# Three pairs of PSUM banks in turn for scores and maxima, and the last feed-forward tile woven into the next attention

**Trace summary.** How to read it: one execution, slowest core, us unless ns; L and a number is a source line. 1 busy time by engine, 2 the same in 40 slices (tenths; PEclk the granted TensorE clock), 3 DMA queues, 4 the chain that set the end, 5 groups by cost and what they waited for, 6 DMA issues and landing times.

```text
span 1510.2 us, 17909 instructions
## 1 busy us (share of the span) xinstructions
PE 1176.4 (78%) x6538; PEld 755.9 (50%) x6538; DVE 898.4 (59%) x1535; ACT 639.0 (42%) x841; POOL 165.4 (11%) x233
## 2 busy tenths in 40 slices
PE   5367997789878997798878987799778987787552
PEld 4123764266525662476426662476326652475442
DVE  3765665567565675567446756567456654444797
ACT  1345235633564245523553256424552255435320
POOL 1700100010001000010001000100001000100454
PEclk9569998999999997999799998899799988898765
DMA  4920433041313141033304131214104230010422
GB/s 96 268 75 2 86 81 90 2 86 33 86 53 64 24 102 69 15 72 90 81 1 86 32 78 61 50 37 102 69 2 86 60 89 10 16 32 32 145 74 73
DMA packets 57845, 98.56 MB, mean 65 GB/s; under 512 B 9208, under 2 KB 27928, under 8 KB 57504
## 3 DMA queue, kind: packets, MB, share of 16 engines
q1 hardware_dynamic: 56000, 90.08, 24.2%
q0 software_dynamic: 1760, 7.34, 1.7%
HBM read 69.51 MB, written 27.30 MB: 64 GB/s over the span
## 4 chain that ended last, share of the span: by engine, by line
PE 54%; DVE 22%; DMA 9%; ACT 7%; issue 5%; SPq 2%; POOL 0%; POOLq 0%; ACTq 0%; DVEq 0%
PE psum L578 7%; DVE NM L1219 7%; PE psum L620 7%; PE psum L776 7%; PE psum L721 6%; PE psum L698 6%; DMA qk_parts<-QT 6%; PE psum L729 4%; PE psum L608 4%; PE psum L782 3%; SPq L1632 2%; PE psum L761 2%; PE psum L504 2%; DMA KS<-qk_parts 2%; PE psum L538 2%
## 5 line engine op out<-in xcount | busy, mean ns | idle before, releaser
L1219 DVE TENSOR_REDUCE NM<-psum 128x2 f32<-128x1024 f32 x256 | 311.5, 1221 | 165.2 <-PE psum L578 165.2
L961 ACT ACTIVATE PR<-psum 128x1024 f32<-128x1024 f32 x256 | 251.2, 1023 | 176.8 <-PE psum L608 175.7
L578 PE MATMUL psum<-KS,QS 48*128 48x512 f32 x512 | 140.5, 543 | 92.5 <-DVE NM L1219 73.2
L608 PE MATMUL psum<-QS,KS 50*128 50x512 f32 x512 | 127.8, 500 | 43.6 <-issue 26.5
L620 PE MATMUL psum<-PR,VA 128*32 128x512 f32 x1024 | 159.2, 698 | 0.3 <-ACT PR L961 0.3
L578 PEld LDWEIGHTS psum<-KS,QS 48*128 48x128 f32 x512 | 58.4, 212 | 190.8 <-DVE NM L1219 156.0
L608 PEld LDWEIGHTS psum<-QS,KS 50*128 50x128 f32 x512 | 60.2, 221 | 99.4 <-issue 53.8
L776 PE MATMUL psum<-WUP_high,Hh 128*128 128x512 f32 x256 | 110.0, 430 | 0.0
L995 ACT ACTIVATE SG<-psum 128x512 f32<-128x512 f32 x64 | 38.1, 595 | 159.2 <-PE psum L729 159.2
L776 PE MATMUL psum<-WUP_low,Hh 128*128 128x512 f32 x256 | 105.0, 410 | 0.0
L1524 POOL CAST NMp<-NM 128x16 fp32r<-128x16 f32 x32 | 10.5, 329 | 784.0 <-DVE NM L1219 784.0
(11 more groups left out here) (191 smaller groups left out, 2387.2 us busy)
## 6 DMA issues: line engine op xcount, KB each, us to landing
qk_parts<-QT SPq DMA_DIRECT2D x32, 512.0 KB, 5.3
HW<-in_hyper SPq DMA_DIRECT2D x32, 512.0 KB, 4.1
QS<-qk_parts SPq DMA_DIRECT2D x96, 128.0 KB, 4.3
KS<-qk_parts SPq DMA_DIRECT2D x96, 128.0 KB, 4.1
XA<-in_x SPq DMA_DIRECT2D x8, 512.0 KB, 5.0
X<-in_x SPq DMA_DIRECT2D x8, 512.0 KB, 4.0
mid<-X SPq DMA_DIRECT2D x8, 512.0 KB, 2.7
x<-mid SPq DMA_DIRECT2D x8, 512.0 KB, 4.3
```

Source lines behind the costliest of these rows:

```text
L578: pe.matmul(psum[:, k + e, :], QS[rows, pair, t * P:(t + 1) * P], KS[rows, pair, :], start=True, stop=True, tile_position=(HALF * e, 0)).t ...
L608: pe.matmul(psum[:, k + e, :], KS[rows, pair, kc * P:(kc + 1) * P], QS[rows, pair, :], start=True, stop=True, tile_position=(HALF * e, 0)) ...
L961: act.activation(PR[:, step % 2, 2 * i:2 * i + 2, :], psum[:, 4 + 2 * i:6 + 2 * i, :], ACT.Exp, scale=SOFTMAX_SCALE).then_inc(*exped.up(b, ...
L1219: dve.tensor_reduce(NM[:, g, t, 2 * i:2 * i + 2], psum[:, k:k + 2, :], AX.X, ALU.max, negate=True).then_inc(*max_reduced.up(b, (pair, t)))
```

**Timings so far.**

| | before |
|---|---|
| median of three runs | 1520.67 us |
| the profiled execution's own time | 1512.0 us |
| its span | 1510.2 us |
| TensorE (PE) busy | 1176.4 us, 78% |
| VectorE (DVE) busy | 898.4 us, 59% |
| ScalarE (ACT) busy | 639.0 us, 42% |
| chain that ended last: PE, DVE, DMA, ACT, issue | 54%, 22%, 9%, 7%, 5% |
| granted TensorE clock over the span | 0.88 |

**Task.**

```python
# block 0: adaptive RMSNorm, attention with 16 heads of 16, SwiGLU feed-forward
q, k, v = split(h @ W_q.T), split(h @ W_k.T), split(h @ W_v.T)
attn = softmax(scale * einsum('bnqd,bnkd->bnqk', q, k), axis=-1)
x = x + a_alpha * (merge(einsum('bnqk,bnkd->bnqd', attn, v)) @ W_o.T)
x = x + f_alpha * swiglu(ada_rmsnorm(x))
# block 1: GEGLU with quantized activations and ternary weights
val, gate = split(rmsnorm_scaled(x) @ up_w.T)          # FF = 1024 each
h = val * gelu(gate)
x = x + act_quant(h) @ weight_quant(down_w).T           # one scale per token
# block 2: adapter with generated weights; block 3: LayerNorm
```

**Patch.** Every score and every maximum takes the next of three pairs of banks (0, 4, 6), by a table; the maxima are made two in each of steps 0 to 7. The maxima rows of groups 2 and 3 are turned at steps 5 and 9 instead of 6 and 11. The group turn moves from the second to the third step of a group. The next batch's norm uses bank 2 alone for both halves, and its parts are put behind steps 8 to 14. The last tile of the second feed-forward is handed to the next batch: its quantization, turn and down product stand around steps 0 and 1 of the next attention and use bank 2, and HV, Q16 and QT16 are split in two so that each half lies in one half of PR; the first two steps' exponentials wait for the tile that lies there.

```diff
-UNITS = (2, 2, 1, 2, 2, 1, 2, 2, 1, 1)
-ROWS_AT = {6: 2, 11: 3}
+ROWS_AT = {5: 2, 9: 3}
+def attention_banks():
+    ring = itertools.cycle((0, 4, 6))
+    table = []
+    for step in range(HEADS):
+        some = step < HEADS - LEAD
+        score0, unit0 = next(ring), next(ring) if some else None
+        score1, unit1 = next(ring), next(ring) if some else None
+        table.append(((score0, score1), (unit0, unit1) if some else ()))
+    return table
+BANKS = attention_banks()
...
-def batch_order(f, b):
+def batch_order(f, b, tail):
     n = b + 1
     more = n < B
+    attn = f["attention"](b)
+    take(attn, 1)
+    take(tail, 2)
+    take(attn, 1)
+    run(tail)
     f["loads"](b)
-    attn = f["attention"](b)
-    take(attn, 10)
+    take(attn, LEAD - 2)
     nn = f["norm_next"](n) if more else idle(0)
-    alternate(6, (attn, 1), (nn, 1))
+    alternate(8, (attn, 1), (nn, 1))
     run(nn)
...
     take(hyp, 1)
-    take(l1, 2)
     run(lead)
-    run(l1)
+    take(l1, 1)
+    return l1
...
+            HV, Q16, QT16 = [], [], []
+            for i in range(2):
+                HV.append(sb(f"HV{i}", [P, FF], F32, s))
+                Q16.append(sb(f"Q16_{i}", [P, FF], BF16, s))
+                QT16.append(sb(f"QT16_{i}", [P, FC, P], BF16, s))
...
             def norm(b, kind, th):
-                return turned(b, kind, th, (th, th) if kind == "A" else (2 * th, 2 * th + 1))
+                return turned(b, kind, th, (2, 2) if kind == "A" else (2 * th, 2 * th + 1))
             def norm_next(n):
-                halves_ = [norm(n, "A", th) for th in range(2)]
-                for turn in range(5):
-                    next(halves_[0])
-                    if turn == 3:
-                        yield
-                    next(halves_[1])
+                first, second = (norm(n, "A", th) for th in range(2))
+                for flows in ((first, second), (first, second), (first,), (first,), (first, second), (second,), (second,)):
+                    for flow in flows:
+                        next(flow)
                     yield
...
                     scores(step, 0)
-                    if count:
-                        maxima(b, *next(later), 0)
+                    if some:
+                        maxima(b, *next(later), some[0])
                     scores(step, 1)
                     if step:
                         products(step - 1)
-                    if kc == 1 and g:
+                    if kc == 2 and g:
                         group_turned(g - 1, 2)
                     if step in ROWS_AT:
                         rows_turned(b, ROWS_AT[step], 2)
-                    if count > 1:
-                        maxima(b, *next(later), 0)
+                    if some:
+                        maxima(b, *next(later), some[1])
                     yield
...
                 def exps(step, i):
                     if i == 0 and step >= 2:
                         act.wait_ge(*mixed.at(b, step - 2))
+                    if step < 2 and b:
+                        t = TT - 2 + step
+                        act.wait_ge(*(q_made.at(b - 1, t) if i == 0 else down_done.at(b - 1, t)))
+                    k = BANKS[step][0][i]
                     act.wait_ge(*scored.at(b, (step, 2 * i + 1)))
...
                 for step in steps:
                     exps(step, 0)
+                    exps(step, 1)
                     if step == G:
                         act.wait_ge(*mixed.at(b, G - 1))
                         act.activation(OA[:, 0, :], psum[:, 3, :], ACT.Copy).then_inc(*oa_first.up(b))
-                    exps(step, 1)
...
-                    yield
+                    if t < TT - 1:
+                        quantized(t, FF)
+                    else:
+                        table(ACT.Exp)
+                    yield
+                yield
+                quantized(TT - 1, FF // 2)
                 yield
                 turn(TT - 1)
```

More of the change, by code:

```diff
@@ L1 @@
+import itertools
 from contextlib import ExitStack
@@ L279, in cond_seq @@
         with ExitStack() as s:
-            HV = sb("HV", [P, 2, FF], F32, s)
-            Q16 = sb("Q16", [P, 2, FF], BF16, s)
-            QT16 = sb("QT16", [P, 2, FC, P], BF16, s)
+            HV, Q16, QT16 = [], [], []
[3 more added lines that the diff above has]
+                QT16.append(sb(f"QT16_{i}", [P, FC, P], BF16, s))
         sb("hold_first", [P, 2 * G * T], F32, big)
@@ L599, in scores @@
                     g, kc = divmod(step, G)
-                    pair, k = GP * g + i, 4 + 2 * i
+                    pair, k = GP * g + i, BANKS[step][0][i]
                     if kc == 0 and i == 0:
@@ L636, in attention @@
                     g, kc = divmod(step, G)
-                    count = UNITS[step] if step < len(UNITS) else 0
+                    some = BANKS[step][1]
                     if step == 0:
@@ L746, in turn @@
                 def turn(t):
-                    tb = psum[:, 4, :].bitcast(BF16)
+                    k = 2 if t == TT - 1 else 4
+                    tb = psum[:, k, :].bitcast(BF16)
                     pe.wait_ge(*q_made.at(b, t))
@@ L750, in turn @@
                         pe.wait_ge(*q_tail.at(b, 1))
-                    bank(4)
+                    bank(k)
                     for f in range(FC):
-                        tr = pe.transpose(tb[:, f * P:(f + 1) * P], Q16[:, t % 2, f * P:(f + 1) * P], ident16[:, :])
+                        tr = pe.transpose(tb[:, f * P:(f + 1) * P], Q16[t % 2][:, f * P:(f + 1) * P], ident16[:, :])
                     tr.then_inc(*q_turned.up(b, t))
-                    free[4] = qt_made.at(b, t)
+                    free[k] = qt_made.at(b, t)
                 def down(t):
+                    k = 2 if t == TT - 1 else 5
                     pe.wait_ge(*qt_made.at(b, t))
-                    bank(5)
+                    bank(k)
                     for f in range(FC):
-                        mm = pe.matmul(psum[:, 5, 0:D], QT16[:, t % 2, f, :], WDN[:, f, :], start=f == 0, stop=f == FC - 1)
+                        mm = pe.matmul(psum[:, k, 0:D], QT16[t % 2][:, f, :], WDN[:, f, :], start=f == 0, stop=f == FC - 1)
                     mm.then_inc(*down_done.up(b, t))
-                    free[5] = x1_down.at(b, t)
+                    free[k] = x1_down.at(b, t)
                 for t in range(TT):
@@ L868, in tensor @@
             first_batch_order(f)
+            tail = idle(0)
             for b in range(B):
-                batch_order(f, b)
+                tail = batch_order(f, b, tail)
+            run(tail)
             last_order(f)
@@ L959, in exps @@
                         act.wait_ge(*mixed.at(b, step - 2))
+                    if step < 2 and b:
+                        t = TT - 2 + step
+                        act.wait_ge(*(q_made.at(b - 1, t) if i == 0 else down_done.at(b - 1, t)))
+                    k = BANKS[step][0][i]
                     act.wait_ge(*scored.at(b, (step, 2 * i + 1)))
-                    act.activation(PR[:, step % 2, 2 * i:2 * i + 2, :], psum[:, 4 + 2 * i:6 + 2 * i, :], ACT.Exp,
+                    act.activation(PR[:, step % 2, 2 * i:2 * i + 2, :], psum[:, k:k + 2, :], ACT.Exp,
                                    scale=SOFTMAX_SCALE).then_inc(*exped.up(b, (step, i)))
@@ L1013, in turn, with quantized @@
                     act.wait_ge(*q_turned.at(b, t))
-                    if b + 1 < B and t == 0:
-                        act.wait_ge(*qk_stored[1].at(b + 1, 1))
-                    act.activation(QT16[:, t % 2, :, :].rearrange("p f t -> p (f t)"), psum[:, 4, :].bitcast(BF16),
-                                   ACT.Copy).then_inc(*qt_made.up(b, t))
+                    act.activation(QT16[t % 2][:, :, :].rearrange("p f t -> p (f t)"),
+                                   psum[:, 2 if t == TT - 1 else 4, :].bitcast(BF16),
+                                   ACT.Copy).then_inc(*qt_made.up(b, t))
+                def quantized(t, cut):
+                    i = t % 2
+                    if t >= 2:
+                        act.wait_ge(*q_turned.at(b, t - 2))
+                    elif t == 1 and b + 1 < B:
+                        act.wait_ge(*qk_stored[1].at(b + 1, 1))
+                    act.wait_ge(*quant_made.at(b, (t, 3)))
+                    act.activation(HV[i][:, 0:cut], HV[i][:, 0:cut], ACT.Identity, scale=quant[:, i, 3:4],
+                                   bias=rounds[:, 0:1]).then_inc(*q_scaled.up(b, t))
+                    act.wait_ge(*q_scaled.at(b, t))
+                    act.activation(Q16[i][:, 0:cut], HV[i][:, 0:cut], ACT.Identity, scale=1.0,
+                                   bias=rounds[:, 1:2]).then_inc(*q_made.up(b, t))
                 for t in range(TT):
@@ L1024, in geglu @@
                             act.wait_ge(*q_made.at(b, t - 2))
+                        elif t == 1 and b + 1 < B:
+                            act.wait_ge(*qk_stored[0].at(b + 1, 1))
                         act.wait_ge(*upg_summed.at(b, (t, hf)))
```

(42 more changed lines are left out.)

**Estimate beforehand.** No engine is full where the change acts; TensorE runs in program order, so its idle bubbles move the end. Terms of 3.5 + 3.3 + 1 + 2.5, about 10 us a batch, some 75 of 1520.67, gave 1446 us, range 1418 to 1488.

**Outcome.** Run time went down by 7.0%.

The changed kernel takes 1413.66 us (median of four runs, 1406.05 to 1420.82) against 1519.3 us for the kernel before on the same chip: a ratio of 0.9305, 95% interval 0.9235 to 0.9375.

The account below looks back on a forecast made before the run.

Parts of the forecast that it names:

- the sum: From the last feed-forward tile to attention's end: 3.5 + 3.3 + 1 + 2.5, about 10 us a batch, some 75 of 1520.67 us.
- a way to end slower: Ring drained at the tail, all attention at clock 0.50: 60 us of steps grow about 6 us a batch, 1570 us; slower 0.04.
- Three pairs of banks: Attention's maxima: reductions run beside scores and products, removing waits of 8.4 us per batch; new waits return some, 3.5 us counted.
- The last tile woven into attention: Tail and first attention steps: step 0 fills the quantize, turn and down chain's idle, 2.5 of 4.4 us per batch.
- The wait for the stored maxima row: Attention: last maxima rows turned at step 9 instead of 11, so the 3.3 us wait for the store goes.
- The earlier norm: Next norm spread from step 8: removes the 1.5 us wait for its low part; sharing a bank cancels some, 1 us counted.

**Why the prediction was too small.**

The forecast was 1446 us, within 1418 to 1488; the direction was right, and so was the place. The kernel went from 1519.3 to 1413.66 us because TensorE waited less between the last feed-forward tile and the end of attention, and spent much less time there at half clock. In the mean of six batches, from the last GELU to the last exponential, it was idle 11.2 us in place of 16.8, and at clock 0.50 for 7.5 us in place of 20.4. The profiled spans fell by 95.2 us: 52.9 us are less idle of TensorE, 42.3 us are the same 6538 matmuls being busy for less time (1176.4 to 1134.1 us). The time at the lower clock level (1.2 of 2.4 GHz) fell from about 362 to 246 us, worked out as 2 x (1 - 0.880) x 1510.2 and 2 x (1 - 0.913) x 1415.0 us.

That the 42.3 us are the clock, the two traces show. TensorE's busy time at clock 0.50 fell from 240.9 to 152.8 us, by 88 us. Eight products took 1.86 us at the lower level and 1.00 at the higher, so that work takes about half as long at full clock: the clock accounts for an estimated 40 to 44 us, and matmuls issued closer together for about 2 us at most. Idle and clock are still not independent, because slower matmuls cover part of a wait.

The step that failed is the sum: about 10 us a batch, 75 in all, each term priced as idle time alone, with every matmul taking as long as before. Of such idle time only 53 us went; the 42 us of shorter matmuls had no term. The clock stood in the prediction only as a way to end slower. A batch gained 12.6 us in the traces (164.4 to 151.8), of which 7.6 were idle and 5.0 shorter matmuls. Term by term (attention has sixteen steps, and row maxima are made in the first eight to ten):

- Three pairs of banks, counted as 3.5 us: steps 2 to 9 fell by 1.9 us only (27.5 to 25.6), and 0.7 of that was idle: this term was far too large. The waits of maxima for a reduction (73.2 us in the whole run before) did not vanish; scores now wait for one (40.3 us), because a score follows a reduction into its bank. The pairs' larger worth is that they let all the maxima be made in eight steps with the clock up: with one pair on the same schedule the kernel took 1475.19 us, steps 4 to 7 20.3 us in place of 15.1. That this is the clock is shown: the same kernel with some score matmuls issued twice, so more work, took 1454.64 us, and those steps 16.2 us, with the granted clock of one batch's steps back from 0.62 to 0.90. The Trainium skill describes something like it, on the page "TensorE: Matmul & The Clock Gate" (section "A second HAM failure mode: psum-queue depth-cycling"): cycling through PSUM banks, TensorE pauses between groups of matmuls often enough for its clock to swing between two levels. The trace agrees in that the clock of those steps was 0.62 against 1.00 though no wait was over 1.4 us; that the pauses alone bring it down is not shown, since the kernel before, also with one pair, had 3.9 us of waits in them at clock 1.00, and the slow steps 4.6 us. The Trainium skill also says on that page (section "What's actually happening") that activity releases the throttle; the run with added matmuls agrees, 0.62 to 0.90.
- The last tile woven into attention, counted as 2.5 us of idle: finishing it first cost 4.1 us a batch (1445.62 us for the kernel). In the batch looked at closely 0.7 us of that was idle and 3.7 us slower matmuls: steps 2 and 3 alone had the same 34 matmuls busy 6.59 us at clock 0.72, against 4.92 at 1.00. That the idle tail alone takes the clock down is not borne out: filling it with matmuls in the kernel before moved the low clock to later steps and left the time as it was (ratio 0.9981, 0.9944 to 1.0019).
- The wait for the stored maxima row, counted as 3.3 us: it was 3.3 us, and in the kernel before the matmuls behind it were slowed by another 1.2 us at the lower clock, four scores taking 0.98 us in place of 0.66 and eight products 1.86 in place of 1.00. With the row turned late again the kernel took 1456.34 us, 5.4 us a batch more: roughly 3.3 of waiting for the store, 2.0 of slower matmuls, and 0.4 for a bank that the norm now holds then.
- The earlier norm, counted as 1 us: 1.3 us a batch by the trace when it is put back two steps (1426.29 us). This term was about right by that, though the ratios of that run and the changed kernel (0.9478 and 0.9305) would make it 26 us in all, some 3 us a batch.

The prices of the parts found by undoing them one at a time add up to 18.2 us a batch (4.1 + 7.4 + 1.3 + 5.4), more than the 12.6 us of the whole. Split by the traces, their idle does add up (7.8 us a batch against 7.6 for the whole), and their busy time does not (10.4 against 5.0). The surplus goes with the lower clock: undoing the four adds 26 us a batch at clock 0.50, while the whole change took away 13.7.

Three things stay open. What takes the clock down in one stretch and not in another with the same waits is not shown. The runs' medians differ by 106 us and the two profiled executions by 95; the profiled one of before was among its faster. And the parts were undone on a chip on which the kernel before is 16 us faster (1503.48 against 1519.3 us) and the changed kernel was not run, so by ratio each part is 12 to 14 us dearer than stated here.

**What to carry to other kernels.**

When TensorE waits often and briefly, price a removed wait with its length and with the granted clock of the matmuls in and behind it: compare their mean durations with those in a stretch at clock 1.00. Filling one idle stretch is no sure gain: here it moved the low clock to later steps. Giving two consumers more banks in turn was worth little here in the waits themselves, since each score still followed the slower reduction into its bank, but it went with a higher clock and let the maxima be finished early enough to hide the store that follows them. And undoing one part of a change prices it together with all that the others then cannot deliver, so such prices need not add up.

**What the hardware showed that I had not expected.**

Issuing two of the score matmuls twice in each of eight steps made a kernel 1.8% faster (ratios of 0.963 and 0.980 to the kernel before, intervals apart). And a stretch at low clock does not show in its waits: with one pair of banks, steps 4 to 7 of one batch ran at 0.62 with waits of 4.6 us, none over 1.4; with the added matmuls at 0.90 with 4.3 us, with three pairs at 1.00 with 4.1 us. It is seen in the matmuls' busy time (17.00, 13.18 and 10.75 us) and in the granted clock.
